# Expert tiles that stream only their filled columns, and weights gathered once per run of tiles

## The edit

Five things are changed together.

- The tile tables get, for each tile, three widths: the filled rows (1 to 256), and 512 or 1 for each half of 128 places, 1 if the half is empty. TensorE loads them into registers and then into shape registers (`widths`, three of each a tile), and both layers' matmuls take their moving size from these.
- A gather of weights for a tile whose expert is that of the tile before gets indices beyond a bound, so that it writes nothing. The rings are cut to NR = 4, so that a quarter's buffer keeps its quarter from tile to tile.
- The first eight weight gathers are issued before the waits for the stores of the base rows and of the normed rows.
- The list has one entry per place, read by two gathers a tile in place of one, and the list gather for tile t+2 is issued after the scatters of tile t-1.
- The program is built with `Bacc` in place of `Bass`.

```diff
@@ -29,7 +30,8 @@
 
 TS = 256
 NT = 2 * OWN // TS + NEXP - 1
-NR = 6
+NR = 4
+NPIECE = NEXP * 4 * 128
 
 NPLACE = NEXP * OWN // 2 + NT * TS // 2
 
@@ -131,7 +133,7 @@
 
 
 def build_nc():
-    nc = bass.Bass("TRN2", target_bir_lowering=False)
+    nc = bacc.Bacc("TRN2", target_bir_lowering=False)
     dt = nc.dram_tensor
 
     x_roll = dt("x_roll", [SEQ, D], F32, kind="ExternalInput").ap()
@@ -784,7 +786,10 @@
         t_et = A.f32(NT)
         t_ts = A.f32(NT)
         t_a = A.f32(NT)
-        t_il = A.f32(NT).bitcast(U32)
+        t_sm = A.f32(NT)
+        t_nv = A.f32(NT)
+        t_wd = A.f32(NT * 3).bitcast(mybir.dt.int32)
+        t_il = A.f32(NT * 2).bitcast(U32)
         t_iw = A.f32(NT * 4).bitcast(U32)
         t_ib = A.f32(NT).bitcast(U32)
         e_lst = [A.f32(4) for _ in range(4)]
@@ -804,8 +806,8 @@
         assert A.off <= stage_mark + 12 * 4096 + 511, A.off
         A.off = top_small
         e_w1 = [A.bf16(4 * D) for _ in range(NR)]
-        e_w2 = [A.bf16(4 * D) for _ in range(NR - 2)]
-        e_w2 += e_w2_last
+        e_w2 = [A.bf16(4 * D) for _ in range(NR)]
+        assert A.off <= SBUF_BYTES
 
         wo_in, x2_st, lst_st, base_st = (sem("wo_in"), sem("x2_st"),
                                                  sem("lst_st"), sem("base_st"))
@@ -852,10 +855,12 @@
                 def list_g(t):
                     if t >= 4:
                         e.wait_ge(y_ok, 4 * (t - 3))
-                    e.indirect_dma_start(
-                        out=e_lst[t % 4], out_offset=None, in_=pairs,
-                        in_offset=bass.IndirectOffsetOnAxis(ap=t_il[:, t:t + 1], axis=0)
-                    ).then_inc(l_in[t % 4], 16)
+                    for s in range(2):
+                        e.indirect_dma_start(
+                            out=e_lst[t % 4][:, 2 * s:2 * s + 2], out_offset=None, in_=slots,
+                            in_offset=bass.IndirectOffsetOnAxis(
+                                ap=t_il[:, 2 * t + s:2 * t + s + 1], axis=0)
+                        ).then_inc(l_in[t % 4], 16)
 
                 def x_g(t):
                     e.wait_ge(tok_ok, t + 1)
@@ -882,8 +887,8 @@
                         e.wait_ge(done, k - NR + 1)
                     e.indirect_dma_start(
                         out=dst[k % NR], out_offset=None, in_=tab[:],
-                        in_offset=bass.IndirectOffsetOnAxis(ap=t_iw[:, k:k + 1], axis=0)
-                    ).then_inc(landed[k % NR], 16)
+                        in_offset=bass.IndirectOffsetOnAxis(ap=t_iw[:, k:k + 1], axis=0),
+                        bounds_check=last_piece, oob_is_err=False).then_inc(landed[k % NR], 16)
 
                 def scatter(t, s):
                     e.wait_ge(y_ok, 4 * t + 2 * (s + 1))
@@ -898,29 +903,28 @@
                 list_g(0)
                 list_g(1)
 
-                e.wait_ge(base_st, 16 * 16)
-                e.wait_ge(x2_st, 16 * 16)
-                w_g(0, e_w1, w1b, m1_q, w1_in)
-                x_g(0)
-                b1_g(0)
-                for k in range(1, NR):
+                for k in range(NR):
                     w_g(k, e_w1, w1b, m1_q, w1_in)
                 for k in range(NR):
                     w_g(k, e_w2, w2b, m2_q, w2_in)
+                e.wait_ge(base_st, 16 * 16)
+                e.wait_ge(x2_st, 16 * 16)
+                x_g(0)
+                b1_g(0)
                 for t in range(NT):
-                    if t + 2 < NT:
-                        list_g(t + 2)
                     if t + 1 < NT:
                         x_g(t + 1)
                         b1_g(t + 1)
+                    if t:
+                        scatter(t - 1, 0)
                     for q in range(2):
                         w_g(4 * t + q + NR, e_w1, w1b, m1_q, w1_in)
                     if t:
-                        scatter(t - 1, 0)
+                        scatter(t - 1, 1)
                     for q in range(2, 4):
                         w_g(4 * t + q + NR, e_w1, w1b, m1_q, w1_in)
-                    if t:
-                        scatter(t - 1, 1)
+                    if t + 2 < NT:
+                        list_g(t + 2)
                     for q in range(4):
                         w_g(4 * t + q + NR, e_w2, w2b, m2_q, w2_in)
                 scatter(NT - 1, 0)
@@ -1047,6 +1051,17 @@
                 e.wait_ge(base_ok, 32)
                 e.wait_ge(tab_ok, 1)
 
+                one = e.alloc_register("one")
+                e.reg_mov(one, 1)
+                rows = [e.alloc_register(f"rows{i}") for i in range(3)]
+
+                def widths(t):
+
+                    for i in range(3):
+                        e.reg_load(rows[i], t_wd[0:1, 3 * t + i:3 * t + i + 1])
+                        e.move_shape([e.shape_register(3 * (t % 8) + i)],
+                                     [[(one, rows[i]), (one, one), (one, one), (one, one)]])
+
                 def turn(t, s):
                     if s == 0:
                         e.wait_ge(xg_in[t % 2], 32 * (t // 2 + 1))
@@ -1069,16 +1084,21 @@
                             e.wait_ge(h_ok, 8 * t + hf // 2 + 1)
                         for s in range(2):
                             for oh in range(2):
+                                shape = e.shape_register(3 * (t % 8) + 1 + s)
                                 r = e.matmul(
-                                    pb[3 + 2 * s + oh],
+                                    pb[3 + 2 * s + oh].shape_from_register(shape),
                                     e_h[t % 2][:, hf * TS + s * 128:hf * TS + (s + 1) * 128],
-                                    e_w2[k % NR][:, hq * D + oh * 512:hq * D + (oh + 1) * 512],
+                                    e_w2[k % NR][:, hq * D + oh * 512:hq * D + (oh + 1) * 512]
+                                    .shape_from_register(shape),
                                     start=(hf == 0), stop=(hf == 15))
                     r.then_inc(m2_q, 1)
 
+                widths(0)
                 turn(0, 0)
                 turn(0, 1)
                 for t in range(NT):
+                    if t + 1 < NT:
+                        widths(t + 1)
                     e.wait_ge(xT_ok, 2 * t + 2)
                     for q in range(4):
                         k = 4 * t + q
@@ -1089,10 +1109,12 @@
                             if hf % 2 == 0 and n >= 3:
                                 e.wait_ge(h_ok, n - 2)
                             for d in range(8):
+                                shape = e.shape_register(3 * (t % 8))
                                 r = e.matmul(
-                                    pb[n % 3][:, (hf % 2) * TS:(hf % 2 + 1) * TS],
+                                    pb[n % 3][:, (hf % 2) * TS:(hf % 2 + 1) * TS]
+                                    .shape_from_register(shape),
                                     e_w1[k % NR][:, d * 512 + hq * 128:d * 512 + (hq + 1) * 128],
-                                    e_xT[t % 2][:, d * TS:(d + 1) * TS],
+                                    e_xT[t % 2][:, d * TS:(d + 1) * TS].shape_from_register(shape),
                                     start=(d == 0), stop=(d == 7))
                             if hq == 1:
                                 r.then_inc(m1_mm, 1)
@@ -1312,15 +1334,43 @@
                                      op=ALU.mult))
                 link(e.tensor_reduce(t_ts, col(t_bg2, 8), axis=AX.X, op=ALU.add))
                 link(e.tensor_tensor(out=t_ts, in0=k_t, in1=t_ts, op=ALU.subtract))
-                link(e.tensor_scalar(out=t_a, in0=t_et, scalar1=1024.0, scalar2=k_p,
+                link(e.tensor_scalar(out=t_a, in0=t_et, scalar1=float(OWN), scalar2=k_p,
                                      op0=ALU.mult, op1=ALU.add))
-                link(e.scalar_tensor_tensor(out=t_il, in0=t_ts, scalar=128.0, in1=t_a,
+                link(e.scalar_tensor_tensor(out=t_a, in0=t_ts, scalar=float(TS), in1=t_a,
                                             op0=ALU.mult, op1=ALU.add))
+                for s in range(2):
+                    link(e.tensor_scalar(out=col(t_il, 2)[:, :, s], in0=t_a, scalar1=128.0 * s,
+                                         scalar2=None, op0=ALU.add))
+
+
+                link(e.tensor_tensor(out=col(t_bg2, 8),
+                                     in0=k_iota.unsqueeze(1).broadcast_to((128, NT, 8)),
+                                     in1=t_et.unsqueeze(2).broadcast_to((128, NT, 8)),
+                                     op=ALU.is_equal))
+                link(e.tensor_tensor(out=col(t_bg2, 8), in0=col(t_bg2, 8),
+                                     in1=t_cnt.unsqueeze(1).broadcast_to((128, NT, 8)),
+                                     op=ALU.mult))
+                link(e.tensor_reduce(t_nv, col(t_bg2, 8), axis=AX.X, op=ALU.add))
+                link(e.scalar_tensor_tensor(out=t_nv, in0=t_ts, scalar=-float(TS), in1=t_nv,
+                                            op0=ALU.mult, op1=ALU.add))
```

(24 more changed lines are left out.)

## The program it belongs to

```python
x = x + attn(layernorm(x), ...)             # 16 heads of 64, 4096 keys
xt = layernorm(x).reshape(-1, 1024)         # 16384 rows of D = 1024
gate_logits = xt @ Wg.T + bg                # 8 experts
w, idx = top_k(gate_logits, 2); w = softmax(w)
h = relu(einsum('td,ehd->eth', xt, W1) + b1)      # W1 [8, 2048, 1024]
y = einsum('eth,eoh->eto', h, W2) + b2            # W2 [8, 1024, 2048]
x = x + (sum over the two chosen experts of w * y)
```

## Where the time went without the edit

| what | value |
|---|---|
| time, median of 3 runs | 2440.76 us (2434.84 to 2607.87) |
| time of the profiled execution | 2425.85 us |
| its span, slowest core | 2424.3 us (cores 2403.1 to 2424.3) |
| TensorE busy | 2004.2 us (83%), 15,620 matmuls |
| ScalarE busy | 1313.1 us (54%) |
| GpSimd busy | 455.9 us (19%) |
| moved by DMA | 361.05 MB, 305.64 MB of it on GpSimd's queue |

### Profiler output for the unedited kernel

How to read it: one execution, slowest core, us unless ns; L and a number is a source line. 1 busy time by engine, 2 the same in 40 slices (tenths; PEclk the granted TensorE clock), 3 DMA queues, 4 the chain that set the end, 5 groups by cost and what they waited for, 6 DMA issues and landing times. The chain is left out here.

```text
span 2424.3 us, 42736 instructions; the slowest of 8 cores (2403.1 to 2424.3 us)
## 1 busy us (share of the span) xinstructions
PE 2004.2 (83%) x15620; PEld 940.6 (39%) x15673; DVE 821.6 (34%) x1840; ACT 1313.1 (54%) x1498; POOL 455.9 (19%) x453
## 2 busy tenths in 40 slices
PE   3558999999999999999887654327888988988886
PEld 2342333323333242332222232114655555655563
DVE  4664545355353554546311344400111101110111
ACT  3437999989999899999999121001221122211221
POOL 2000000100000000000000011233444434434441
PEclk9778999999999999999999766559999999999998
DMA  7223333343333343433332624989999999999993
GB/s 211 90 81 75 75 76 74 66 91 73 72 83 69 72 84 68 82 69 73 70 70 53 190 29 14 100 199 309 290 296 300 288 301 293 295 298 290 301 305 82
DMA packets 75354, 361.05 MB, mean 149 GB/s; under 512 B 15480, under 2 KB 28392, under 8 KB 49136
## 3 DMA queue, kind: packets, MB, share of 16 engines
q0 software_dynamic: 44624, 305.64, 48.8%
q1 hardware_dynamic: 30528, 52.68, 10.5%
HBM read 384.74 MB, written 104.28 MB: 202 GB/s over the span
## 5 line engine op out<-in xcount | busy, mean ns | idle before, releaser
L556 ACT ACTIVATE arena<-PB,arena 128x1024 bf16<-128x1024 f32 x1024 | 1061.6, 1113 | 102.4 <-PE PB L463 93.3
L1150 ACT ACTIVATE arena<-PB,arena 128x256 bf16<-128x256 f32 x368 | 149.5, 474 | 695.9 <-PE PB L1092 364.8
L463 PE MATMUL PB<-arena 64*128 64x512 bf16 x2048 | 402.5, 388 | 51.2 <-ACT arena L556 34.5
L475 PE MATMUL PB<-arena 128*64 128x512 bf16 x2048 | 413.1, 405 | 9.4 <-DVE arena L697 8.6
L1092 PE MATMUL PB<-arena 128*128 128x256 bf16 x2944 | 349.0, 277 | 39.4 <-issue 30.5
L1072 PE MATMUL PB<-arena 128*128 128x512 bf16 x1426 | 328.9, 388 | 3.4 <-issue 1.1
L1092 PEld LDWEIGHTS PB<-arena 128*128 128x128 bf16 x2944 | 287.5, 99 | 102.0 <-issue 60.9
L463 PEld LDWEIGHTS PB<-arena 64*128 64x128 bf16 x2048 | 105.4, 93 | 408.2 <-issue 408.2
L379 PE MATMUL PB<-arena 128*64 128x512 bf16 x1536 | 261.4, 393 | 0.0
L1340 DVE COPY arena<-PB 128x1024 bf16<-128x1024 bf16 x46 | 31.8, 691 | 541.6 <-PE PB L1056 541.6
L1072 PEld LDWEIGHTS PB<-arena 128*128 128x128 bf16 x1472 | 145.1, 100 | 171.4 <-issue 14.6
(11 more groups left out here) (136 smaller groups left out, 1433.5 us busy)
## 6 DMA issues: line engine op xcount, KB each, us to landing
w1b<-w1t POOLq DMA_DIRECT2D x32, 1024.0 KB, 8.0
w2b<-w2t POOLq DMA_DIRECT2D x32, 1024.0 KB, 8.0
arena<-x_roll SPq DMA_DIRECT2D x48, 512.0 KB, 6.5
arena<-arena SPq DMA_DIRECT2D x384, 32.0 KB, 1.9
out<-arena SPq DMA_DIRECT2D x16, 512.0 KB
arena<-wqk POOLq DMA_DIRECT2D x8, 512.0 KB, 9.9
x2d<-arena SPq DMA_DIRECT2D x16, 256.0 KB
arena<-wv POOLq DMA_DIRECT2D x4, 512.0 KB, 5.1
```

The costliest lines, as they stand in the source:

```text
L463: r = e.matmul(pb[(n % 2) * 2 + hp], a_k[p % 2][hp * 64:(hp + 1) * 64, j * 128:(j + 1) * 128], a_q[p % 2][hp * 64:(hp + 1) * 64, c * 512:( ...
L475: r = e.matmul(pb[4][hp * 64:hp * 64 + 64, :], a_v[p // 2 % 2][:, v0 + hp * 64:v0 + hp * 64 + 64], a_p[:, (n % NP) * 1024 + hp * 512:(n % ...
L556: e.activation(out=a_p[:, (n % NP) * 1024:(n % NP + 1) * 1024], in_=PB[:, (n % 2) * 1024:(n % 2 + 1) * 1024], func=AF.Exp, bias=s_bias[:, ...
L1150: r = e.activation(out=e_h[t % 2][:, hf * TS:(hf + 1) * TS], in_=pb[(8 * t + n) % 3][:, hh * TS:(hh + 1) * TS], func=AF.Relu, bias=e_b1[t ...
```

## A guess before measuring

The prediction took full DMA engines and a nearly full TensorE to bound the expert stage. It summed 134 + 60 + 10 - 35 - 15 - 46, about 105 us less, to 2335 us, range 2260 to 2440 us.

## Measured

Faster: a run takes 5.9% less time than it did.

The changed kernel takes 2294.88 us (median of 4 runs, 2277.19 to 2420.03) against 2439.57 us for the kernel before: a ratio of 0.9408, 95% interval 0.9326 to 0.949, so about 145 us less. Each list holds one run in which one die ran at a lower clock and took longer; ratios, and the ranges of runs given further down, leave such runs out.

What follows compares the result with a forecast made beforehand.

Steps and rivals of the forecast that it cites:

- Two limits meet there: Expert stage, 23 tiles of about 33.5 us: DMA engines full (share 1.00 at 295 GB/s) while TensorE is 90% busy.
- The gaps largely go, 60 us: Expert stage: with eight of 23 weight sets fetched, TensorE's gaps of about 4 us a tile largely go, 60 us less.
- The narrowing takes 134 us of TensorE's work: Expert-stage matmuls: first layer from 346 to about 265 us, second from 342 to about 288 us, 134 us less.
- a floor of 22 us that GpSimd sets for short tiles: Empty and small expert tiles: GpSimd's some 15 gathers and scatters a tile set about 22 us, costing 35 us in all.
- 15 for changes of expert: At a change of expert, 8 MB need 29 us, which a short last tile hides only in part: 15 us cost.
- The estimate of 60 ns for a matmul of few columns: Part-filled and empty expert tiles: each matmul of few columns was estimated to take 60 ns on TensorE.
- Three register loads a tile, 46 us: Expert stage: three register loads and shape moves a tile, taken at 2 us a tile, cost 46 us.
- The earlier first gathers, 10 us: Start of the expert stage: issuing the first weight gathers earlier was worth 10 us.
- The rival of 2600 us: Expert-stage matmuls with register shapes issue 60 ns slower, 265 us more, about 2600 us; slower by over 2% had chance 0.14.

## Looking back

### Why the prediction was right

The prediction was 2335 us, 105 us less, in a range of 2260 to 2440 us, faster by over 2% with a chance of 0.72. The kernel went from 2439.57 to 2294.88 us, 145 us less, so the time came out 40 us below the forecast. The mechanism was right; that the sum came so near is in part luck, since large terms of it were wrong both ways.

The main cause of the 145 us is the skip of weights that are in place already. The kernel before had two limits of almost the same height in its expert stage, DMA engines at a share of 1.00 and TensorE at 90% busy. The kernel with the skip alone took 0.9576 of the time before, the one with neither skip nor narrowing 0.9833: 0.026 of 2435 us, about 62 us. The narrowing alone, with the DMA engines still full, gave nothing (0.988 against 0.9833, intervals overlapping). On top of the skip it gave 0.9576 - 0.9408 = 0.017, about 41 us. Put the other way round, the skip is worth about 115 us once the matmuls are narrow. Some 29 us (a ratio of 0.988, interval 0.9836 to 0.9923) came with the mere change of the build class, and the rest, some 11 us between 0.988 and 0.9833, is within the uncertainty.

Point by point:

- "Two limits meet there": right, and the square of runs shows it. The mean time of 22 tiles by core was 730 us before, 725 us with neither part, 716 us with the narrowing alone, 641 us with the skip alone, 603 us with both.
- "The gaps largely go, 60 us": right in size, about 62 us by the ratios. On the six faster cores the skip gave tiles of 28.7 us, TensorE with hardly a gap; on the other two they took 30.2 us.
- "The narrowing takes 134 us of TensorE's work": too much. TensorE's busy time in the stage fell by 138 us in the mean of the cores, from 696 to 558 us, but it was 667 us with the skip alone: 109 us belong to the narrowing. As time it gave less still: the prediction took off 50 us (35 for a floor of 22 us that GpSimd sets for short tiles, 15 for changes of expert) and kept 84; 41 us remained. The estimate of 60 ns for a matmul of few columns was high; 48 of them took 1.34 us, 28 ns each.
- "Three register loads a tile, 46 us": this is the term that was mis-sized most. It was priced with no row behind it, and is about 0: with the loads in every tile, full widths and the skip, TensorE set the pace with tiles of 28.7 us and showed no gap for them, and the shape moves run under the matmuls of the tile before.
- "The earlier first gathers, 10 us": not so. With them put back the first tile ended 13 us earlier in the mean of the cores, and the kernel took a ratio of 0.9325.
- The build class was not in the sum at all, though the diff shows it. It acts ahead of the expert stage. With it alone, the base stage, which the change leaves as it is, ended by core 15 to 60 us earlier, and the first tile 34 us earlier in the mean (1626.8 against 1661.1 us), while the 22 tiles behind it took 729 us, as before. The trace shows what is gone: Bacc leaves out 5,146 of 7,144 separate semaphore instructions on core 0, and linked VectorE steps of 0.19 us follow every 0.22 us in place of 0.29 us.
- The rival of 2600 us, matmuls slower by 60 ns when sized by a register, did not come: a full one costs 221 ns either way.

The prediction's own terms add up to 108 us, which it gave as about 105. They came near 145 us because two errors the right way (46 us for registers that cost nothing, 29 us for the build left out) outweighed the 43 us by which the narrowing was overrated and the 10 us of the early gathers: 108 + 46 + 29 - 43 - 10 = 130 us. Of the other 15 us, 11 are those that no run assigns, and 2 are the skip's 62 in place of 60.

Where the narrowing's gain went can be read from the ends of tiles. From the 1st to the 19th tile's end the changed kernel takes 525.0 us in the mean of the cores, with the skip and full widths 526.0 us: nothing. The last four tiles take 78.4 us against 115.0 us: all of it. The gain is that of empty and part-filled tiles at the end. The two empty tiles of core 0 took 12.1 and 14.1 us, three of the four of core 7 took 21.5 to 25.8 us, where the prediction had put a floor of 22 us. In the filled part, a last tile of an expert that has few rows saves almost nothing. Such a tile and the one after it, core 0 of the changed kernel (start, length, instruction, idle before it; the tile starts at 1855.03 us):

```profile
1855.03 1.34 PE L1113 MATMUL PB<-arena 128*128 128x0 bf16 x48
...
1862.35 1.04 PE L1071 MATMUL PB<-arena 128*128 128x128 bf16 x8 [2.30 <-DMA arena<-x2d,arena]
1862.48 1.03 POOL L888 DMA_INDIRECT arena<-w1b,arena  x1 [0.30 <-issue]
1863.18 5.14 PE L1088 MATMUL PB<-arena 128*128 128x0 bf16 x32
...
1868.62 4.00 PE L1088 MATMUL PB<-arena 128*128 128x0 bf16 x32
...
1872.57 0.97 POOL L859 DMA_INDIRECT arena<-pairs,arena  x1 [0.31 <-issue]
1872.92 14.13 PE L1113 MATMUL PB<-arena 128*128 128x0 bf16 x128 [0.30 <-issue]
...
1879.06 0.99 POOL L888 DMA_INDIRECT arena<-w2b,arena  x1 [0.31 <-issue]
1881.82 0.17 DVE L1384 CAST arena<-arena 128x2 uint32<-128x2 f32 x1 [12.30 <-DMA arena<-pairs,arena]
...
1882.26 0.97 POOL L870 DMA_INDIRECT arena<-x2d,arena  x1 [2.21 <-DVE arena L1384]
...
1892.98 1.03 PE L1071 MATMUL PB<-arena 128*128 128x128 bf16 x8 [5.93 <-DMA arena<-x2d,arena]
...
1893.81 8.30 PE L1088 MATMUL PB<-arena 128*128 128x0 bf16 x32
```

TensorE has some 13 us of work in the few-row tile (128 x 28 ns, twice 4.00 us, and 1.2 us of transposes) and spends 17.9 us on it. Meanwhile GpSimd issues the new expert's eight pieces, and the list and the rows of the tile after come behind them: the list lands after 1881.5 us, the rows at 1893 us, TensorE stands idle for 5.93 us, and then works below the full clock (32 matmuls in 8.30 us, 7.07 us elsewhere; granted clock 0.85 from 1893.8 to 1902.0 us). The two tiles take 54.3 us (1855.2 to 1909.5 us); two full ones take 57.4 us. Two experiments bear on this. With the list issued earlier the kernel was slower, a ratio of 0.9531, and the rows still landed behind the weights. With no weights fetched after the first tile at all, tiles 2 to 19 fell from 515 to 523 us to 472 to 480 us on four cores, so the new experts' weights hold some 44 us there, where the prediction had put 15 us; but a few-row tile still took 20.6 us on these cores, and the slowest core, on the other die, kept 533 us, with gaps in TensorE's own issue.

These gaps are the second cause, and on the slowest core (7) of the changed kernel the larger one by the profile: 58.5 us of waits on TensorE's own issue in the first layer, 13 us of waits for rows after the first tile. They fall on the tiles that the narrowing should shorten. Its first layer of a few-row tile, 128 matmuls, lasts from 1792.74 to 1804.5 us, 11.8 us, where core 0 needs 5.1 us (1855.03 to 1860.1 us):

```profile
1792.74 1.35 PE L1113 MATMUL PB<-arena 128*128 128x0 bf16 x48
...
1795.36 0.27 PE L1113 MATMUL PB<-arena 128*128 128x0 bf16 x5 [0.51 <-issue]
...
1797.65 0.25 PE L1113 MATMUL PB<-arena 128*128 128x0 bf16 x3 [0.58 <-issue]
1798.42 0.17 PE L1113 MATMUL PB<-arena 128*128 128x0 bf16 x1 [0.52 <-issue]
```

So the loss has at least two causes. How much time each would give back on the slowest core, and what in a few-row tile costs the last 8 us on the other die (GpSimd's fifteen instructions and its wait for a scatter, for one), stay open.

### What to carry to other kernels

When two engines are both near full, price each part of a change with the other limit standing: here the narrower matmuls alone were worth nothing, and about 41 us once the transfers were skipped. Work taken from an engine is time only where nothing else waits in line; look at the short pieces (a last tile of few rows, an empty one) and ask what still has to arrive in them. And treat a change of build class or of anything that touches every instruction as a term of its own, since it can move stages that the diff does not name.

### What the runs showed of the hardware

- A matmul of very few columns with its own weight load costs 28 ns when nothing waits (48 in 1.34 us), an eighth of a 512-column one (221 ns at full clock). The Trainium skill, TensorE: Matmul & The Clock Gate, section Back-to-back issue gap, gives an issue floor of about 25 ns for 1 to 64 columns; the trace agrees to within 3 ns.
- Sizes from shape registers cost the matmul nothing that shows (221 ns for 512 columns either way), and loading three of them was hidden under the matmuls before it, 0.48 us apart in the queue.
- In each profiled execution of the changed kernel one die's cores showed TensorE waiting on its own issue in the first layer, 27 to 59 us over the stage, and the other die's under 6 us; in the second execution it was the other die. With full widths and the skip, the two cores with tiles of 30.2 us had such waits (12.3 us on core 5, 14.9 us on core 7), core 0 with 28.7 us had none. The shape registers are not their cause: the kernel before, without them, has 16 to 35 us of such waits on cores 0 to 3 after the first tile and none on the other die. What these gaps are no row here shows.
- A weight gather whose indices are all out of bounds moves nothing, but GpSimd still spends about 1.0 us on it: with most of them skipped the first layer's took 1012 ns each, with all of them fetched 1013 ns, and 950 ns in the kernel before, which has no bound (also when built with Bacc).
